# Softmax division moved from the attention outputs to P, with the order of three rounds changed

### What does this kernel compute?

```python
def _L0_xattn_ref(x, context, Wq, Wk, Wv, Wo, bo):
    ...
    scores = jnp.einsum('bhid,bhjd->bhij', q, k) * scale
    attn = jax.nn.softmax(scores, axis=-1)
    out = jnp.einsum('bhij,bhjd->bhid', attn, v)
    out = out.transpose(0, 2, 1, 3).reshape(B, Sq, h * d)
    return out @ Wo + bo
...
    def step(c, xt):
        ft = jax.nn.sigmoid(xt @ wf.T + c @ uf.T + bf)
        it = jax.nn.sigmoid(xt @ wi.T + c @ ui.T + bi)
        gt = jnp.tanh(xt @ wc.T + c @ uc.T + bc)
        c = ft * c + it * gt
        return (c, None)
```

### What was edited?

From batch 2 on (`SCALED = 2`) VectorE inverts the sums of two heads at a time, ScalarE multiplies each head's P by them, and TensorE's transposes wait for that. The outputs are then split straight from bank 7, and the job "ot" is gone from rounds 2 to 7. In rounds 2 to 6 ("k", n, 0) and, in even rounds, ("v", b, 2) move to another turn, and VectorE takes some of the v copies. In round 7 "kv" and "gfi" of batch 6 move ahead, the latter by parts, and the halved normalisation behind the round is gone. In rounds 0 and 1 VectorE's statistics, standardisations, splits and inverse sums are in another order.

```diff
@@ -32,6 +32,7 @@
 EARLY_GROUPS = 2
 HALVES = 5
 QUAD = 4
+SCALED = 2
 BIG = 1e30
 HEADS0 = NB * H0
 
...
@@ -281,13 +282,16 @@
                 first = [[("k", 1, 3)], [("xt", 2), ("v", 2, 0), ("wo", 0)], [("q", 2, 0)], [("v", 2, 1)]]
                 second = [[], [("k", 2, 0), ("k", 2, 1)], [("xc", 0)], [("gfi", 0), ("ot", 1)]]
             elif b == NB - 1:
-                first = [[], [("wo", b - 1)], [("kv", 0), ("kv", 1)], [("ot", b)]]
-                second = [[("k", b, 2), ("k", b, 3)], [("gc", b - 2), ("v", b, 2)], [("xc", b - 1)], []]
+                first = [[], [("wo", b - 1)], [("kv", 1)], [("kv", 2)]]
+                second = [[("k", b, 2), ("k", b, 3)], [("gc", b - 2), ("v", b, 2), ("kv", 0)], [("xc", b - 1), ("gfi", b - 1)], []]
             else:
                 even = b % 2 == 0
-                first = [[], [("q", b, 1) if even else ("xt", n), ("v", b, 2), ("wo", b - 1)], [("k", n, 0), ("k", n, 1)], [("v", n, 1)]]
-                second = [[("k", b, 2), ("k", b, 3)], [("gc", b - 2), ("v", n, 0)], [("xc", b - 1)] if even else [("q", n, 0), ("xc", b - 1)],
-                          [("gfi", b - 1), ("ot", b)]]
+                if even:
+                    first = [[], [("q", b, 1), ("wo", b - 1)], [("k", n, 1)], [("v", n, 1)]]
+                    second = [[("k", b, 2), ("k", b, 3)], [("gc", b - 2), ("v", b, 2), ("v", n, 0), ("k", n, 0)], [("xc", b - 1)], [("gfi", b - 1)]]
+                else:
+                    first = [[], [("xt", n), ("v", b, 2), ("wo", b - 1)], [("k", n, 1)], [("v", n, 1)]]
+                    second = [[("k", b, 2), ("k", b, 3)], [("gc", b - 2), ("v", n, 0), ("k", n, 0)], [("q", n, 0), ("xc", b - 1)], [("gfi", b - 1)]]
                 if b == 5:
                     second[0].append(("ct", 0))
                     first[1].insert(0, ("ct", 1))
...
@@ -296,16 +300,16 @@
 
         BEFORE0 = [("xt", 0), ("k", 0, 0), ("q0", 0, 0)]
         FIRST0 = [("q0", 0, 1), ("k", 0, 1)]
-        AFTER0 = [("gfi", NB - 2), ("gc", NB - 2), ("wo", NB - 1), ("kv", 2)] + [(n, NB - 1) for n in ("cl", "x1", "gfi", "gc", "xo")]
+        AFTER0 = [("gc", NB - 2), ("wo", NB - 1)] + [(n, NB - 1) for n in ("cl", "x1", "gfi", "gc", "xo")]
 
         def left_by(key):
             if key[0] == "v":
-                return "dve" if key[2] == LT - 1 else "act"
+                return "dve" if key[2] == LT - 1 or key[2] == 0 and key[1] % 2 == 0 and key[1] >= 4 else "act"
             if key[0] in ("wo", "ct"):
                 return "dve"
             return "act" if key[0] in ("ot", "gfi", "gc", "kv", "xo") else "both"
 
-        J1 = Jobs([bank[i] for i in (4, 5, 0, 7, 6)], [bank[1], bank[6], bank[0]], [bank[i] for i in (2, 0, 6, 3, 1, 2, 4, 5, 3)],
+        J1 = Jobs([bank[i] for i in (4, 5, 0, 7, 6)], [bank[1], bank[6], bank[0]], [bank[i] for i in (2, 6, 1, 2, 4, 5, 3)],
                   [(key, left_by(key)) for key in BEFORE0 + FIRST0 + [k for p in range(HEADS0 // 2) for i in range(2) for k in around0(p, i)] + AFTER0], {"xc": bank[7]})
         SBANK = [bank[2], bank[3], bank[4], bank[5]]
 
...
@@ -560,7 +564,10 @@
 
             def turn(g):
 
-                pe.wait_ge(expd, g + 1)
+                if g < SCALED * H0:
+                    pe.wait_ge(expd, g + 1)
+                else:
+                    pe.wait_ge(scaled, g - SCALED * H0 + 1)
                 for i in range(LT):
                     m = pe.transpose(SBANK[g % QUAD][:, i * S:(i + 1) * S], P[:, g % QUAD, i * 128:(i + 1) * 128], ident[0:S, 0:S])
                 m.then_inc(ptd, 1)
...
@@ -611,6 +618,19 @@
                 lo, n = GATES[key[0]]
                 for j in pieces:
                     m = product(J1.bank(key)[0:S, 0:n], [t[:, j, :] for t in xc], [t[:, j, lo:lo + n] for t in Wg], j == pieces[0], j == pieces[-1])
+                return m
+
+            def gates_by_parts(key):
+
+                lo, n = GATES[key[0]]
+                dst = J1.bank(key)[0:S, 0:n]
+                pe.wait_ge(h1, J1.high[("xc", key[1])])
+                for j in range(2 * KD):
+                    pe.matmul(dst, xc[0][:, j, :], Wg[0][:, j, lo:lo + n], start=j == 0, stop=False)
+                    pe.matmul(dst, xc[0][:, j, :], Wg[1][:, j, lo:lo + n], start=False, stop=False)
+                emptied(("xc", key[1]))
+                for j in range(2 * KD):
+                    m = pe.matmul(dst, xc[1][:, j, :], Wg[0][:, j, lo:lo + n], start=False, stop=j == 2 * KD - 1)
                 return m
 
             def half_gates(name, pieces, source, start):
...
@@ -697,17 +717,15 @@
                         pe.wait_ge(wo_split, 1)
                     pe.wait_ge(otl, b + 1)
                     for c in range(4):
-                        if b == NB - 1 and c == 2:
-                            pe.wait_ge(otl, NB + 1)
                         m = product(dst[0:S, 0:D], [t[:, b % 2, c, :] for t in (oTh, oTl)], [w[:, c, :] for w in Wo0], c == 0, c == 3)
                 elif name == "gfi":
                     if b == 0:
                         pe.wait_ge(wg_split, 2 * KD)
-                    if b < NB - 1:
+                    if b < NB - 2:
                         emptied(("xc", b))
                         m = gates(key, range(2 * KD))
                     else:
-                        m = half_gates(name, range(KD), "x1", False)
+                        m = gates_by_parts(key) if b == NB - 2 else half_gates(name, range(KD), "x1", False)
                 elif name == "gc":
                     m = gates(key, range(2 * KD)) if b < NB - 1 else half_gates(name, range(KD), "x1", False)
                 elif name == "ct":
...
@@ -783,7 +801,7 @@
                     m = pe.matmul(dst, cval[:, k, i * 128:(i + 1) * 128], Wctx[:, k, I1:2 * I1], start=k == 0, stop=k == KD - 1)
                 m.then_inc(vcd, 1)
 
-            pe.wait_ge(normed, NB + 1)
+            pe.wait_ge(otl, NB)
             pe.wait_ge(celld, NB + 1)
             turn_rows(bank[7], cell2, KD).then_inc(cell_t, 1)
             pe.wait_ge(cell_e, 1)
...
@@ -991,9 +1009,18 @@
                     act.wait_ge(pvd, g // H0)
                 copy(PT0[:, g % H0, :], SBANK[g % QUAD][:, 0:LT * S]).then_inc(pt_a, 1)
 
+            def scale(g):
+                act.wait_ge(inverted, (g - SCALED * H0) // 2 + 1)
+                act.activation(P[:, g % QUAD, 0:L], P[:, g % QUAD, 0:L], ACT.Identity, scale=esum[:, g:g + 1]).then_inc(scaled, 1)
+
             def out_high(b):
-                act.wait_ge(normed, b + 1)
-                copy(oTh[:, b % 2, :, :], chunks(oT0[:, :], 4)).then_inc(oth, 1)
+                if b < SCALED:
+                    act.wait_ge(normed, b + 1)
+                    src = oT0[:, :]
+                else:
+                    act.wait_ge(pvd, b + 1)
+                    src = bank[7][:, 0:4 * S]
+                copy(oTh[:, b % 2, :, :], chunks(src, 4)).then_inc(oth, 1)
 
             def beside(key):
                 name, b = key[0:2]
...
@@ -1015,7 +1042,7 @@
                 elif name == "k":
                     copy(kT0[0][:, key[2], :], src[:, 0:LE]).then_inc(h1, 1)
                 elif name == "v":
-                    if key[2] == 0 and b >= 2:
+                    if b >= 2:
                         act.wait_ge(pvd, b - 1)
                     copy(v0[:, s, key[2], :], src[:, :]).then_inc(e1a, 1)
                 elif name == "q0":
...
@@ -1073,6 +1100,8 @@
             for p in range(HEADS0 // 2):
                 b, c = divmod(p, H0 // 2)
                 turned(2 * p)
+                if c == 3 and b == NB - 1:
+                    weights_high(1)
                 if p and p % (H0 // 2) == 0:
                     out_high(p // (H0 // 2) - 1)
                 for key in around0(p, 0):
...
@@ -1092,19 +1121,21 @@
                         beside(later[0])
                         later = later[1:]
                     exps(2 * p + 4)
+                    if 2 * p + 2 >= SCALED * H0:
+                        scale(2 * p + 2)
+                        scale(2 * p + 3)
                     exps(2 * p + 5)
+                    if 2 * p + 2 >= SCALED * H0:
+                        scale(2 * p + 4)
+                        scale(2 * p + 5)
                 for key in later:
                     beside(key)
-                if b == NB - 1 and c == 3:
-                    weights_high(1)
                 if p in (3, 4):
                     gates_high(p - 1)
                 if p == 5:
                     gates_high(0)
                     gates_high(1)
-            for i in range(2):
-                act.wait_ge(normed, NB + i)
-                copy(oTh[:, (NB - 1) % 2, 2 * i:2 * i + 2, :], chunks(oT0[:, i * 2 * S:(i + 1) * 2 * S], 2)).then_inc(oth, 1)
+            out_high(NB - 1)
             for key in AFTER0:
                 beside(key)
                 if key == ("cl", NB - 1):
...
@@ -1276,7 +1307,11 @@
                     low(key, xc[1][:, KD:2 * KD, :], chunks(src[:, 0:KD * S], KD), xc[0][:, KD:2 * KD, :]).then_inc(e1v, 1)
```

(78 more changed lines are left out.)

### Where does the old version spend its time?

One profiled execution on the slowest core, in us unless ns is written; L12 is line 12 of the kernel. 1 busy time (PEld: TensorE's weight loads), 2 busy tenths in 40 slices (PEclk: granted clock), 3 DMA queues, 4 the chain that ended last, 5 costly groups with the idle time before them and its releaser, 6 DMA issues.

```text
span 276.0 us, 5155 instructions; the slowest of 8 cores (273.7 to 276.0 us)
## 1 busy us (share of the span) xinstructions
PE 256.3 (93%) x1902; PEld 205.4 (74%) x1902; DVE 194.2 (70%) x447; ACT 142.8 (52%) x351; POOL 64.6 (23%) x77
## 2 busy tenths in 40 slices
PE   5899994989999999999999999997888999999995
PEld 2468783869988988888797988877766656777774
DVE  2798867895995983995886595483687656957640
ACT  1385664664466475176275655473363426575620
POOL 1143715440610420340080050060180200000000
PEclk9999999999999999999999999997999999999999
DMA  5999982001001001000000000019160095482200
GB/s 74 280 256 358 296 302 86 0 2 54 2 2 54 2 2 54 4 0 2 0 0 4 1 2 2 0 59 341 59 228 2 1 313 221 152 305 78 76 0 15
DMA packets 6480, 25.46 MB, mean 92 GB/s; under 512 B 1096, under 2 KB 2008, under 8 KB 5176
## 3 DMA queue, kind: packets, MB, share of 16 engines
q1 hardware_dynamic: 6456, 25.14, 28.6%
HBM read 25.04 MB, written 0.10 MB: 91 GB/s over the span
## 4 chain that ended last, share of the span: by engine, by line
PE 77%; DVE 9%; ACT 5%; DMA 3%; issue 3%; POOL 1%; SPq 0%; DVEq 0%; ACTq 0%; POOLq 0%
PE bank L554 13%; PE bank L556 12%; PE bank L555 12%; PE bank L577 7%; PE bank L920 6%; PE bank L598 6%; PE bank L565 4%; DMA cT<-in_ctx_t 3%; PE bank L604 2%; PE bank L676 2%; PE bank L675 2%; PE bank L663 1%; PE bank L664 1%; DVE oTl L1327 1%; PE bank L911 1%
## 5 line engine op out<-in xcount | busy, mean ns | idle before, releaser
L985 ACT ACTIVATE P<-bank,nmax 100x361 f32<-100x361 f32 x64 | 35.3, 565 | 37.6 <-DVE nmax L1245 37.6
L410 POOL TENSOR_TENSOR RS<-MV,nhalf 100x1 f32<-100x1 f32 x18 | 11.1, 617 | 123.9 <-DVE MV L1199 69.9
L1245 DVE TENSOR_REDUCE nmax<-bank 100x1 f32<-100x361 f32 x64 | 29.7, 524 | 1.5 <-PE bank L598 1.5
L1251 DVE COPY PT<-bank 128x300 f32<-128x300 f32 x32 | 14.8, 463 | 18.8 <-PE bank L565 18.7
L1352 DVE TENSOR_TENSOR wL<-w_raw,wH 128x1024 fp32r<-128x1024 f32 x18 | 22.0, 1250 | 7.7 <-ACT wH L961 7.7
L565 PE MATMUL bank<-ident,P 100*128 100x100 f32 x192 | 22.0, 249 | 0.1
L1210 DVE TENSOR_TENSOR kT0L<-bank,kT0H 128x362 fp32r<-128x362 f32 x32 | 16.2, 530 | 7.4 <-ACT kT0H L961 7.1
L577 PE MATMUL bank<-PT,v 128*64 128x100 f32 (+1 forms) x384 | 19.9, 263 | 0.7 <-DVE v L1279 0.7
L565 PEld LDWEIGHTS bank<-ident,P 100*128 100x128 f32 x192 | 19.2, 140 | 1.7 <-ACT P L985 0.3
L577 PEld LDWEIGHTS bank<-PT,v 128*64 128x64 f32 (+1 forms) x384 | 18.2, 145 | 2.6 <-issue 1.5
L554 PE MATMUL bank<-WgH,xcH 128*100 128x512 f32 (+1 forms) x56 | 20.0, 357 | 0.0
(11 more groups left out here) (266 smaller groups left out, 690.6 us busy)
## 6 DMA issues: line engine op xcount, KB each, us to landing
w_raw<-in_wmoe SPq DMA_DIRECT2D x5, 1536.0 KB, 8.2
w_raw<-in_wmoe SPq DMA_DIRECT2D x4, 1024.0 KB, 9.3
cT<-in_ctx_t SPq DMA_DIRECT2D x8, 362.0 KB, 5.7
w_raw<-in_wmoe SPq DMA_DIRECT2D x4, 512.0 KB, 3.9
Wg_raw<-in_wgate SPq DMA_DIRECT2D x1, 1536.0 KB, 13.7
w_raw<-in_w SPq DMA_DIRECT2D x4, 256.0 KB, 8.1
Wlat<-in_wlat SPq DMA_DIRECT2D x1, 768.0 KB, 11.3
X<-in_x SPq DMA_DIRECT2D x1, 672.0 KB, 11.2
```

What stands on the lines that cost most here:

```text
L985: act.activation(P[:, g % QUAD, 0:L], SBANK[g % QUAD][0:S, 0:L], ACT.Exp, bias=nmax[:, g:g + 1], accum_out=esum[:, g:g + 1]).then_inc(expd, 1)
L1245: dve.tensor_reduce(nmax[:, g:g + 1], SBANK[g % QUAD][0:S, 0:L], AX.X, ALU.max, negate=True).then_inc(maxed, 1)
```

### What were the times without the change?

| what | value |
|---|---|
| time, median of 3 runs | 277.44 us (277.28 to 277.51) |
| the profiled execution: time, span | 277.77 us, 276.0 us |
| TensorE busy | 256.3 us, 93% of the span |
| VectorE busy | 194.2 us, 70% |
| ScalarE busy | 142.8 us, 52% |
| GpSimd busy | 64.6 us, 23% |
| chain of waits: TensorE, VectorE, ScalarE, DMA | 77%, 9%, 5%, 3% |

### Faster or slower?

New time over old: 1.0084, so slower.

The changed kernel takes 279.75 us (median of 4 runs, 279.46 to 279.85), the kernel before 277.36 us on the same chip (4 runs, 277.24 to 277.51). The ratio is 1.0084, 95% interval 1.0067 to 1.0102: slower by 2.4 us.

A forecast was written before the change was run, and what follows sets the result against it. The prediction took TensorE to bound the eight rounds, with slack in rounds 0 to 1 and 7. Its terms, 1.7 + 1.8 + 1.5 - 1.0 = 4.0 us gained, took 277.4 to 273.4 us, range 269.5 to 277.0.

The forecast's parts named there:

- the charge for the longer chain: Rounds 2 to 6, odd pairs, between scores and next transposes: chain outgrows covering products, 0.2 us a round, 1.0 us lost.
- The four transposes of the inverse: From round 2 on, four TensorE transposes go: 0.35 us a round over five rounds, 1.7 us gained.
- Round 7, net 1.8 us gained: Last round: 3.3 us from TensorE's wait and the value products, less about 1.5 us of new waits.
- slow value products: Last round: 48 value products take 3.76 us at granted clock 0.62, would take about 2.3, so 1.4 us gained.
- 1.5 us of new waits: Last round: gate and context products no longer cover the layer norm of the last rows, about 1.5 us back.
- the wait for the spread inverse: Last round: TensorE's 1.9 us wait before the value products goes, the gate product taking its place.
- Rounds 0 and 1, 1.5 us gained: Rounds 0 and 1: standardised rows come earlier; of a wait totalling 1.9 us, 1.5 us counted as gained.
- My strongest way to the other side: Six rounds: scalings delay P transposes and K copies, 11.4 us against 5.0 gained, 283.8 us; slower by over 0.2%: 0.11.

### Why was the prediction wrong?

I forecast 4.0 us faster, and the kernel became 2.4 us slower. The main cause is the division of P in ScalarE's row: with the reciprocals and scalings taken out, the changed kernel took 271.9 us instead of 279.75, 5.7 us below the kernel before. ScalarE's copies, and VectorE's behind them, came later by the length of the scalings and by the waits for the reciprocals, and TensorE, busy without a gap in these rounds before, waited for them.

**What failed: the charge for the longer chain of maximum, exponential, reciprocal and scaling in front of the transposes, "I charge 0.2 us in each of rounds 2 to 6, 1.0 us in all."** By the traces rounds 2 to 6 grew from 110.67 to 116.58 us, with 1.2 us of gain already in it. The cost is 7.1 us in place of 1.0. It is made of 5.2 us for the scalings (116.58 against 111.39 us without them) and 1.9 us for the new order of the jobs (111.39 against 109.51 us with the old order and no scalings). The split is not the only one: in the old order the scalings cost 8.7 us (118.16 against 109.51), and the new order gives 1.6 us of it back. The step failed in three ways.

- It looked only at the wait between the scores and the transposes. That wait was indeed small, 0.5 us in all. But ScalarE runs its instructions in the order written, and the copies of V, K, P and xc stand behind the scalings; in round 4 the last of them ends 7.25 us after the first exponential began, against 4.8 us before. VectorE stood idle for 2.0 us until ScalarE had copied K, so its own copy of P came late, and the next scores waited for that. With the order of before put back in rounds 2 to 6 and the scalings kept, the wait stood on P itself, 5.1 us, and the kernel took 281.6 us. The Trainium skill says in "TensorE: Matmul & The Clock Gate", in the section "Architectural detail: the array is 16× 32×32, not 1× 128×128", that ScalarE and VectorE are strictly first in, first out; the rows of round 4, where each copy follows the scalings without a gap and in the order written, agree.
- It left out the hand-offs. Each group of four goes from ScalarE's sum to VectorE's reciprocal and back twice. With full-width scalings that wait for no reciprocal the kernel took 275.2 us, 4.6 us less, of which 1.6 us can be the half clock that this run didn't meet. In rounds 2 to 6 alone the hand-offs are 2.7 us and the scalings themselves 2.5 us.
- It took the scaling at 475 ns, from a copy of the same width out of PSUM; it measured 597 ns, and 293 ns with a single column. For an ACTIVATE with one pointer operand per partition the Trainium skill's "ScalarE: Activation LUTs", in the section "What ACT_TABLE_LOAD costs", states about 280 ns plus 0.833 ns a column; by that the estimate is 581 ns for 361 columns and 281 ns for one. The trace agrees within 5%.

**The four transposes of the inverse that fall away in each round, 1.7 us gained.** The step held in kind, and measured 1.2 us: with neither scalings nor the new order, rounds 2 to 6 take 109.51 us against 110.67. TensorE's busy time fell by 1.6 us there (110.04 to 108.48), and 0.4 us went back into a wait for VectorE's copy of V.

**Round 7, net 1.8 us gained, from a wait of 1.9 us and slow value products (1.4 us) less 1.5 us of new waits.** Missed. Round 7 grew from 19.57 to 24.22 us and the stretch behind it shrank from 87.85 to 83.31, together +0.1 us. The value products were slow on two of the eight cores of the kernel before only, of which the slowest was one; so the 1.4 us is no gain on the other six. On the slowest core the wait for the spread inverse and the slow value products are gone as forecast, but the gate product in front of them waits 2.3 us for the copy of xc behind ScalarE's scalings, and then runs at half the clock in their place. The clock does not decide it: core 4 of either kernel kept the full clock, and took 105.65 us before and 105.90 us after from the value products of round 6 to the end. Without the scalings round 7 takes 21.13 us, at the full clock; so this term too was lost to them, up to 3.1 us (1.6 us of it the clock). With the old order of round 7 and the scalings kept the kernel took 279.58 us, no different; on the cores at the full clock that order was 0.5 us shorter.

**Rounds 0 and 1, 1.5 us gained by the standardised rows coming earlier.** Right in its direction, too small: the value products of round 1 start 4.2 us earlier. 3.2 us of it are in round 1 (23.83 to 20.61 us). There the standardised rows no longer keep TensorE waiting for 1.7 us, and the wait for the low part of the outputs, which the forecast didn't count, fell from 2.5 to 1.2 us. Besides, the other seven cores of the kernel before took 24.3 to 24.8 us for round 1, at a mean granted clock of 0.86 to 0.93, and all eight of the changed kernel take 20.6 us at 1.00; that too was not forecast. The other 1.0 us lies before round 1, where cores differ by over 1 us in one run, and isn't attributed.

**The sum.** In the order of the terms: 1.2 gained, 0.1 lost in round 7 and behind it, 4.2 gained, 7.1 lost, which is 1.8 us slower, the difference of the spans. My strongest way to the other side, a ScalarE that delays the copies behind each group by the whole 1.9 us in each of six rounds (11.4 us, and 283.8 us for the kernel), had the mechanism but not the size: the scalings cost 8.3 us from round 2 to round 7 in the traces, 1.4 us a round.

### What carries over to other kernels?

An engine that is 52% busy can have no room for more where its row is the link between two steps of the bounding engine. Before work is put on such an engine, write down what stands behind it in its row until the bounding engine next waits, and add each round trip to a third engine at full length. Work of the bounding engine moved in front of a longer chain hides part of it, but the moved jobs then wait for their own buffers: here the move gained 1.6 us with the chain and cost 1.9 us without it.

### What did the runs show of the hardware?

- A scaling out of and into SBUF, 100 by 361 in f32 with a factor per partition, takes 597 ns; with one column it takes 293 ns. Half its time doesn't depend on the width.
- The half clock (1.2 GHz in place of 2.4) comes to some cores and not to others in one execution of one program. In the profiled execution of the changed kernel, core 5 had a granted clock of 0.53 from 189 to 191 us, after TensorE's wait of 2.3 us, and took 24.22 us for round 7, while core 4 kept the full clock after the same wait, over the same jobs, and took 22.66 us. Core 0 had the full clock in round 7 (22.65 us) and lost it in round 5 instead, where its mean was 0.94, and took 118.16 us for rounds 2 to 6, against 116.5 to 116.6 on the others. Since the time is that of the slowest core, one such core is enough for 1.6 us. The Trainium skill, in "TensorE: Matmul & The Clock Gate", section "What's actually happening", calls the throttled state the default one, which activity releases; that the cores differ is from the rows here.
- The low part of the outputs of round 0, a subtraction of 128 by 400 on VectorE, took 1.89 us in the kernel before, from 44.65 us, while GpSimd ran two subtractions on the gate weights from 42.51 to 46.11 us. In the changed kernel it took 0.57 us with GpSimd idle. "GPSIMD Engine Reference" of the Trainium skill, section "1. Specifications", says that GpSimd shares its SBUF interfaces with VectorE and contends with instructions that have two SBUF inputs, as this one has. These two rows agree. But in the changed kernel another subtraction with two SBUF inputs, 128 by 768, took 0.95 us at 38.53 us beside GpSimd's work and 0.96 us at 42.69 us with GpSimd idle; there it was GpSimd's pair that took 5.26 us instead of 3.60. So VectorE was not the one held up each time, and no run isolated it.
